# Mirroring the tokens' Gram matrix on TensorE: lower blocks turned out of the rows above, in a fused attention and mixture-of-experts kernel

## The chip, the cores and the metric

The kernel runs on all 8 cores of one Trainium2 chip. Each core takes 4 of the 32 images and shares nothing with the others. The metric is the device time in microseconds of the slowest core. Most executions agree within 0.3%.

## The reference, cut to what matters

Per image `x` is 128 channels by 1024 positions, in float32.

```python
h = group_norm(x)                                   # 32 groups
q, k, v = split(qkv_w @ h + qkv_b)
x = x + proj_w @ (v @ softmax(q.T @ k * scale).T) + proj_b
t = tokens(x)                                       # 1024 tokens of 128 values

xn0 = layer_norm(t)
xn = xn0 / (norm(xn0) + EPS)
scores = xn @ xn.T                                  # the Gram matrix, 1024 x 1024, symmetric
weights = softmax(scores * scores)                  # rows
t = t + weights @ xn0

f = layer_norm(t)
t = t + shared_expert(f) + top_2_of_8_experts(f)    # hidden width 64 each
```

The change is in the `scores` and `weights` of the second attention. Since the Gram matrix is symmetric and every entry is at most 1 in size, the kernel takes exp(s*s) without subtracting a row maximum, so the matrix of exponentials is symmetric too; the rows are divided by their sums after the multiplication with `xn0`.

## The kernel before, in words

Tokens are cut into T = 8 tiles of 128 (P = 128). Matrix products that need float32 accuracy are made of three products of float32r parts, high times high, high times low and low times high (`three`, and `three_wide`, which makes a 128x1024 result in two halves of 512 columns, six matmuls in all). Others are plain float32 matmuls of 128 columns, each of which appears in the profile as two MATMUL records. A transpose by TensorE against `ident` is one record.

PSUM holds three slots of 128x1024 (`slots`) that all stages share in the order of the list `USES`: use number i takes slot i mod 3 and, in `fill`, waits until the use three places earlier has been read. Two more banks, `total`, accumulate the outputs in the order of `SUMS`. Each engine runs one list of calls, written out by hand in the order in which a planner put them; the four images overlap, so while image n is in one stage, image n+1 is in the stage before.

The stages of an image that the change touches or moves:

- `gram(n, t)` on TensorE makes row tile t of the Gram matrix, 128x1024, with `three_wide`: six matmuls of 512 columns.
- `exp1(n, t)` on ScalarE squares the slot into `e1[:, t, :]`, which frees the slot, then takes the exponential in place, with the row sums going to `e1_rows`. It waits until `context_tile(n-1, t)` has read the old `e1[:, t, :]`.
- `context_tile(n, t)` on TensorE multiplies `e1[:, t, :]` with the normalised tokens, 8 float32 matmuls (16 records), accumulating over t; `invert_rows` and `add_context` on VectorE finish it.
- `turn_normed2`, `route`, `shared`, `turn_combine`, `expert(n, k, q)` and `down(n, k, q)` are the mixture of experts: `route` (16 matmuls of 16 columns) needs `normed2_hi` on ScalarE and `normed2_lo` on VectorE of what `turn_normed2` turned. `pick_experts` and `combine_picks` on VectorE make the combine weights; `turn_combine` turns them, ScalarE copies them out, and they go to memory (`spread_store`) and come back spread over partitions (`spread_load`, 8 DMAs of 256 KB an image). `gated` on VectorE multiplies gate and up. `weigh(n, 0, q)` on GpSimd and `weigh(n, 1, q)` on VectorE multiply with the combine weights once their `spread_load` has landed. `down(n, k, q)` waits for `weigh(n, k, q)`; the one with q = 0 first adds the shared expert (8 records of L989).
- `store_result(n, k)`, 256 KB, follows `write_result(n, k)` on VectorE; it is in the same queue (SyncE's) as the loads.
- At the start the folding of the weights (`fold_queries`, `fold_values`) and the group means of image 0 share TensorE with a few `warm_up` matmuls.

Of the kernel before, what the change touches and what calls it, by code (L numbers as in the profile page):

```python
# [14 lines left out]
P = 128  # L15
# [14 lines left out]
SLOTS = 3  # L30
USES = [
    ("groups", 0), ("fold_queries", 0), ("fold_values", 0), ("query", 0), ("value", 0), (("scores", 0), 0),
    (("scores", 1), 0), (("scores", 2), 0), (("turned", 0), 0), (("scores", 3), 0), (("turned", 1), 0),
    (("turned", 2), 0), ("groups", 1), (("turned", 3), 0), (("scores", 4), 0), (("scores", 5), 0), (("scores", 6), 0),
    (("turned", 4), 0), (("scores", 7), 0), (("turned", 5), 0), ("query", 1), (("turned", 6), 0), (("turned", 7), 0),
    (("scores", 0), 1), (("scores", 1), 1), (("scores", 2), 1), (("scores", 3), 1), ("attended", 0),
    (("scores", 4), 1), ("value", 1), (("scores", 5), 1), ("groups", 2), (("scores", 6), 1), (("scores", 7), 1),
    ("cosine", 0), ("query", 2), (("gram", 0), 0), (("scores", 0), 2), (("scores", 1), 2), (("scores", 2), 2),
    (("gram", 1), 0), (("scores", 3), 2), (("gram", 2), 0), (("scores", 4), 2), (("gram", 3), 0), ("attended", 1),
    (("scores", 5), 2), (("gram", 4), 0), ("value", 2), (("gram", 5), 0), (("gram", 6), 0), (("scores", 6), 2),  # L40
    (("scores", 7), 2), ("groups", 3), (("gram", 7), 0), ("query", 3), ("normed2", 0), ("cosine", 1), ("router", 0),
    ("shared", 0), ("combine", 0), ("attended", 2), (("expert", 0, 0), 0), (("expert", 0, 1), 0),
    (("expert", 0, 2), 0), (("expert", 0, 3), 0), (("expert", 1, 0), 0), ("value", 3), (("expert", 1, 1), 0),
    (("expert", 1, 2), 0), (("gram", 0), 1), (("expert", 1, 3), 0), (("scores", 0), 3), (("scores", 1), 3),
    (("scores", 2), 3), (("gram", 1), 1), (("scores", 3), 3), (("gram", 2), 1), (("gram", 3), 1), (("gram", 4), 1),
    (("scores", 4), 3), (("gram", 5), 1), (("scores", 5), 3), (("gram", 6), 1), (("scores", 6), 3),
    (("scores", 7), 3), (("gram", 7), 1), ("cosine", 2), ("normed2", 1), ("router", 1), ("shared", 1), ("combine", 1),
    ("attended", 3), (("expert", 0, 0), 1), (("expert", 0, 1), 1), (("expert", 0, 2), 1), (("expert", 0, 3), 1),
    (("expert", 1, 0), 1), (("gram", 0), 2), (("expert", 1, 1), 1), (("gram", 1), 2), (("expert", 1, 2), 1),
    (("expert", 1, 3), 1), (("gram", 2), 2), (("gram", 3), 2), (("gram", 4), 2), (("gram", 5), 2), (("gram", 6), 2),  # L50
    (("gram", 7), 2), ("cosine", 3), (("gram", 0), 3), (("gram", 1), 3), (("gram", 2), 3), (("gram", 3), 3),
    (("gram", 4), 3), ("normed2", 2), (("gram", 5), 3), ("router", 2), (("gram", 6), 3), (("gram", 7), 3),
    ("shared", 2), (("expert", 0, 0), 2), ("combine", 2), (("expert", 0, 1), 2), (("expert", 0, 2), 2),
    (("expert", 0, 3), 2), (("expert", 1, 0), 2), (("expert", 1, 1), 2), (("expert", 1, 2), 2), (("expert", 1, 3), 2),
    ("normed2", 3), ("router", 3), ("shared", 3), ("combine", 3), (("expert", 0, 0), 3), (("expert", 0, 1), 3),
    (("expert", 0, 2), 3), (("expert", 0, 3), 3), (("expert", 1, 0), 3), (("expert", 1, 1), 3), (("expert", 1, 2), 3),
    (("expert", 1, 3), 3),
]
# [13 lines left out]
def build(nc, x, x_tokens, gn_w, gn_b, qkv_w, qkv_b, proj_w, proj_b, router, s_gate, s_up, s_down, w_gate, w_up, w_down,  # L72
          scratch, out):
    ctx = ExitStack()
    with ctx:
# [353 lines left out]
        def _(eng):  # L429
# [89 lines left out]
            for i in range(0, 4):  # L519
                weigh(3, 0, i)  # L520
# [1292 lines left out]
```

## Time and profile before

| | |
|---|---|
| median of 3 runs | 359.12 us (358.77 to 359.19) |
| span of the profiled execution, slowest core (core 0) | 355.6 us (8 cores: 354.6 to 355.6) |
| what lies around that span, by the median | 3.5 us |
| TensorE busy | 343.2 us, 97% |
| VectorE, ScalarE, GpSimd busy | 226.8, 180.0, 59.2 us |
| mean granted TensorE clock, by core | 0.990 to 0.995 |
| DMA | 29.0 MB, mean 82 GB/s |

The profiled execution's own time is its span of 355.6 us and what lies around it; no time of it outside the span is given, so the medians stand for it. Busy time of TensorE is the union of modelled intervals: a matmul of 512 columns is shown as 390 ns long while the next starts 230 ns after it. What one costs is read from starts, not from durations.

### The profile page before, as it was taken

To read this page: it belongs to the slowest core of one execution; us is meant where nothing else is said; L and a number is where in the kernel's file an instruction comes from. 1 tells how busy PE (TensorE), PEld (TensorE's weight loads), DVE (VectorE), ACT (ScalarE), POOL (GpSimd) and SP (SyncE) were. 2 spreads that over 40 slices of the span, in tenths; PEclk is the share of its full clock that TensorE was granted. 3 is DMA by queue.
4 is the path that set the end of the run, shared out by engine and by line. 5 is a ranking of instruction groups with operands and counts; after the bars stand their busy time and mean duration, and the time that the engine had idled before them with its cause. 6 is when DMAs were issued, how large, how long until landed. Compare 5 with 4: busy or idle time off the path is not lost.

```text
span 355.6 us, 6187 instructions; the slowest of 8 cores (354.6 to 355.6 us)
## 1 busy us (share of the span) xinstructions
PE 343.2 (97%) x2301; PEld 308.8 (87%) x2301; DVE 226.8 (64%) x593; ACT 180.0 (51%) x260; POOL 59.2 (17%) x56
## 2 busy tenths in 40 slices
PE   5799999999999999999999999999999999999996
PEld 4679989788898999888899999888899999888785
DVE  2576489988896886757748286645632635578543
ACT  1466762465776515336785312349865767234320
POOL 2300000330205410025120010031300100250050
PEclk9899999999999999999999998999999999999999
DMA  5320105565555352081154535052100000730281
GB/s 148 103 63 2 62 1 132 120 131 132 131 117 130 71 125 45 8 212 24 41 153 91 118 70 125 6 155 83 60 2 0 3 0 2 154 85 31 45 220 65
DMA packets 27630, 29.02 MB, mean 82 GB/s; under 512 B 7184, under 2 KB 20944, under 8 KB 27600
## 3 DMA queue, kind: packets, MB, share of 16 engines
q1 hardware_dynamic: 22912, 24.10, 27.8%
q10 hardware_dynamic: 4688, 4.53, 5.0%
q8 instruction: 18, 0.29, 0.4%
q14 instruction: 12, 0.10, 0.1%
HBM read 13.80 MB, written 2.23 MB: 45 GB/s over the span
## 4 chain that ended last, share of the span: by engine, by line
PE 86%; SPq 4%; DVE 3%; DMA 3%; ACT 2%; issue 1%; ACTq 1%; DVEq 0%
PE total L939 16%; PE total L894 13%; PE slot L820 8%; PE slot L821 8%; PE total L993 8%; PE slot L823 8%; PE slot L814 5%; PE slot L816 5%; PE slot L815 5%; SPq L347 4%; PE total L989 2%; DMA proj_b_rows<-in_L_conv_proj_b 2%; PE slot L904 2%; PE slot L961 1%; PE slot L963 1%; PE slot L867 1%
## 5 line engine op out<-in xcount | busy, mean ns | idle before, releaser
L894 PE MATMUL total<-e0T,values 128*128 128x128 f32 x512 | 62.9, 280 | 1.0 <-ACT values L534 0.5
L894 PEld LDWEIGHTS total<-e0T,values 128*128 128x128 f32 x512 | 61.2, 195 | 2.8 <-issue 0.8
L939 PEld LDWEIGHTS total<-x,e 128*128 128x128 f32 x512 | 59.7, 192 | 1.1
L939 PE MATMUL total<-x,e 128*128 128x128 f32 x512 | 60.2, 275 | 0.0
L1261 DVE TENSOR_REDUCE negmax<-slot 128x1 f32<-128x1024 f32 x32 | 38.9, 1221 | 18.9 <-PE slot L823 18.2
L554 ACT ACTIVATE e<-slot,negmax 128x1024 f32<-128x1024 f32 x32 | 35.6, 1113 | 25.3 <-DVE negmax L1261 16.0
L578 ACT ACTIVATE e<-slot 128x1024 f32<-128x1024 f32 x32 | 32.6, 1018 | 22.0 <-PE slot L823 21.0
L604 ACT ACTIVATE silu<-slot 128x512 f32<-128x512 f32 x32 | 19.2, 599 | 38.1 <-PE slot L816 35.9
L454 POOL TENSOR_TENSOR e0T<-e0T 128x512 f32<-128x512 f32 x16 | 21.4, 1359 | 101.2 <-DMA e0T<-combine_scratch 100.9
L580 ACT ACTIVATE e<-e 128x1024 f32<-128x1024 f32 x32 | 33.9, 1060 | 0.9
L1340 DVE TENSOR_TENSOR e0T<-silu,slot 128x512 f32<-128x512 f32 x32 | 21.9, 684 | 19.0 <-ACT silu L604 18.8
L1269 DVE STREAM_TRANSPOSE blocks<-e 128x1024 f32<-128x1024 f32 x24 | 29.5, 1233 | 5.3 <-DMA e0T<-blocks 4.2
L993 PE MATMUL total<-routed_down,e0T 128*128 128x128 f32 x256 | 32.4, 278 | 0.0
L993 PEld LDWEIGHTS total<-routed_down,e0T 128*128 128x128 f32 x256 | 30.6, 191 | 1.6
L820 PE MATMUL slot<-h_hi,u_hi 128*128 128x512 f32 x64 | 26.5, 415 | 1.1 <-DVE u_lo L1327 0.7
L821 PE MATMUL slot<-h_lo,u_hi 128*128 128x512 f32 x64 | 25.1, 392 | 0.0
L481 POOL TENSOR_TENSOR ln_pow<-ln_base,exponents 128x16 f32<-128x16 f32 x4 | 11.6, 2909 | 52.0 <-DVE ln_base L1504 52.0
L820 PE MATMUL slot<-cos_hi 128*128 128x512 f32 x48 | 20.0, 418 | 0.0
L823 PE MATMUL slot<-h_hi,u_lo 128*128 128x512 f32 x64 | 19.8, 391 | 0.0
L821 PE MATMUL slot<-cos_lo,cos_hi 128*128 128x512 f32 x48 | 18.8, 393 | 0.0
L461 POOL TENSOR_TENSOR imageT<-imageT,vp_bias_rows 128x1024 f32<-128x1024 f32 x4 | 9.6, 2396 | 44.9 <-DMA imageT<-in_x_tokens 41.4
L1302 DVE SCALAR_TENSOR_TENSOR tokens<-total,e_rrows,tokens 128x128 f32<-128x128 f32 x32 | 8.7, 343 | 12.0 <-PE total L939 12.0
(175 smaller groups left out, 594.5 us busy)
## 6 DMA issues: line engine op xcount, KB each, us to landing
e0T<-blocks SPq DMA_DIRECT2D x160, 64.0 KB, 2.0
e0T<-combine_scratch SPq DMA_DIRECT2D x24, 256.0 KB, 6.5
image<-in_x SPq DMA_DIRECT2D x8, 256.0 KB, 3.9
imageT<-in_x_tokens SPq DMA_DIRECT2D x4, 512.0 KB, 4.5
e0T<-blocks ACTq DMA_DIRECT2D x32, 64.0 KB, 2.1
out<-tokens SPq DMA_DIRECT2D x8, 256.0 KB, 2.0
e0T<-combine_scratch ACTq DMA_DIRECT2D x8, 256.0 KB, 4.6
e<-in_L_ffn_W_gate SPq DMA_DIRECT2D x1, 256.0 KB, 4.4
```

The costliest lines, as they stand in the source:

```text
L554: eng.activation(e0[:, t % 2, :], whole(slot), ACT.Exp, bias=negmax[:, t:t + 1], accum_out=den[:, t:t + 1]).then_inc(slot_read[slot], 1)
L578: eng.activation(e1[:, t, :], whole(slot), ACT.Square).then_inc(slot_read[slot], 1)
L580: eng.activation(e1[:, t, :], e1[:, t, :], ACT.Exp, accum_out=e1_rows[:, n % 2, t:t + 1])\
L820: eng.matmul(slots[slot][:, k, :], a_hi, b_hi[:, cols(k)], start=True, stop=False)
L821: eng.matmul(slots[slot][:, k, :], a_hi, b_lo[:, cols(k)], start=False, stop=False)
L823: last = eng.matmul(slots[slot][:, k, :], a_lo, b_hi[:, cols(k)], start=False, stop=True)
L894: last = eng.matmul(total[k][:, tile(j)].rearrange("p (a j) -> p a j", a=QUADS), values[:, m, :], exps[:, m], start=(m == 0), stop=(m == T ...
L939: last = eng.matmul(total[k][:, tile(j)], e1[:, t, tile(i)], x1[n % 2][:, t, :], start=(t == 0 and j == 0), stop=(t == T - 1 and j == TK - ...
L993: last = eng.matmul(total[k][:, tile(j)], hidden[:, q, tile(k * TK + j)], routed_down[:, q, :], start=False, stop=(q == Q - 1 and j == TK ...
L1261: eng.tensor_reduce(negmax[:, t:t + 1], whole(slot), AX.X, ALU.max, negate=True).then_inc(max_done, 1)
L1269: eng.transpose(blocks[:, pair % 2, :, half, :].rearrange("p c (m j) -> p m c j", j=32), e0[:, t % 2, :].rearrange("p (m c i) -> p m c i", ...
L1340: eng.tensor_tensor(hidden[:, q, cols(k)], silu[:, slot, :], slots[slot][:, 1, :], ALU.mult)\
```

## The change

In row tile t only the columns from `MIRRORED[t] * 128` on are computed: 8, 8, 6, 6, 4, 4, 2 and 2 blocks of 128 columns, with three matmuls for each half of 512 that is touched, 512 or 256 columns wide. The blocks to the left of the diagonal pair are turned by TensorE out of the rows of exponentials above, `e1[:, i, tile(t)]`, into the same slot: 0, 0, 2, 2, 4, 4, 6 and 6 transposes. They wait until `exp1` of all rows above the pair is done. `exp1` then copies the turned part into `e1` (an ACTIVATE with row sums of its own), and squares and exponentiates only the rest. `invert_rows` adds the two row sums first; `clear_mirror_sums` sets those of tiles 0 and 1 to zero once. Every engine's order and the order of the slots are new.

```diff
+MIRRORED = [0, 0, 2, 2, 4, 4, 6, 6]
...
             def exp1(n, t):
...
-                eng.activation(e1[:, t, :], whole(slot), ACT.Square).then_inc(slot_read[slot], 1)
+                own = slice(MIRRORED[t] * P, N)
+                if MIRRORED[t] > 0:
+                    turned = slice(0, MIRRORED[t] * P)
+                    eng.activation(e1[:, t, turned], whole(slot)[:, turned], ACT.Copy,
+                                   accum_out=e1_rows[:, n % 2, 1, t:t + 1])
+                eng.activation(e1[:, t, own], whole(slot)[:, own], ACT.Square).then_inc(slot_read[slot], 1)
                 eng.wait_ge(slot_read[slot], before + 1)
-                eng.activation(e1[:, t, :], e1[:, t, :], ACT.Exp, accum_out=e1_rows[:, n % 2, t:t + 1])\
+                eng.activation(e1[:, t, own], e1[:, t, own], ACT.Exp, accum_out=e1_rows[:, n % 2, 0, t:t + 1])\
                    .then_inc(e1_done, 1)
...
             def gram(n, t):
...
-                three_wide(slot, hi[:, tile(t)], lo[:, tile(t)], hi, lo).then_inc(slot_filled[slot], 1)
+                own = MIRRORED[t] * P
+                parts = [(k, max(own - k * CHUNK, 0)) for k in range(K) if own < (k + 1) * CHUNK]
+                for k, left in parts:
+                    dst, part = slots[slot][:, k, left:], slice(k * CHUNK + left, (k + 1) * CHUNK)
+                    eng.matmul(dst, hi[:, tile(t)], hi[:, part], start=True, stop=False)
+                    eng.matmul(dst, hi[:, tile(t)], lo[:, part], start=False, stop=False)
+                for k, left in parts:
+                    dst, part = slots[slot][:, k, left:], slice(k * CHUNK + left, (k + 1) * CHUNK)
+                    last = eng.matmul(dst, lo[:, tile(t)], hi[:, part], start=False, stop=True)
+                if MIRRORED[t] > 0:
+                    eng.wait_ge(e1_done, n * T + MIRRORED[t])
+                for i in range(MIRRORED[t]):
+                    last = eng.transpose(slots[slot][:, i // TK, tile(i % TK)], e1[:, i, tile(t)], ident[:, :])
+                last.then_inc(slot_filled[slot], 1)
...
             def invert_rows(n):
                 eng.wait_ge(e1_done, T * (n + 1))
-                eng.reciprocal(e1_rrows[:, :], e1_rows[:, n % 2, :]).then_inc(rrows_done, 1)
+                eng.tensor_tensor(e1_sums[:, :], e1_rows[:, n % 2, 0, :], e1_rows[:, n % 2, 1, :], ALU.add)\
+                   .then_inc(rows_summed, 1)
+                eng.wait_ge(rows_summed, n + 1)
+                eng.reciprocal(e1_rrows[:, :], e1_sums[:, :]).then_inc(rrows_done, 1)
```

Of the new orders, the parts that the prediction speaks of. TensorE, at the start, around the router, in image 2's and 3's Gram stages and at the end:

```diff
             warm_up(9)
+            fold_queries()
             group_means(0)
-            fold_queries()
-            fold_values()
             warm_up(2)
             warm_up(1)
+            fold_values()
...
-            turn_cosine(2, 1)
...
             turn_normed2(1)
+            turn_cosine(2, 1)
             attend(3, 4)
             route(1)
...
             gram(2, 3)
             context_tile(2, 0)
+            gram(2, 4)
+            gram(2, 5)
             context_tile(2, 1)
+            context_tile(2, 2)
+            gram(2, 6)
+            gram(2, 7)
...
             down(2, 0, 0)
             turn_normed2(3)
+            for i in range(1, 4):
+                down(2, 0, i)
             route(3)
+            down(2, 1, 0)
             shared(3)
+            down(2, 1, 1)
+            down(2, 1, 2)
+            expert(3, 0, 0)
+            down(2, 1, 3)
             turn_combine(3)
-            for i in range(0, 4):
+            for i in range(1, 4):
                 expert(3, 0, i)
-            for i in range(0, 3):
-                expert(3, 1, i)
+            expert(3, 1, 0)
+            expert(3, 1, 1)
             down(3, 0, 0)
+            down(3, 0, 1)
+            expert(3, 1, 2)
+            down(3, 0, 2)
             expert(3, 1, 3)
-            for i in range(1, 4):
-                down(3, 0, i)
+            down(3, 0, 3)
             for i in range(0, 4):
                 down(3, 1, i)
```

SyncE's queue, at the start and at the end, and VectorE at the end:

```diff
             load_image(0)
             load_group()
+            load_image(1)
             load_tokens(0)
-            load_image(1)
+            load_image(2)
             load_experts()
...
+            spread_store(3)
             store_result(2, 0)
-            spread_store(3)
             spread_load(3, 0, 0)
+            store_result(2, 1)
             spread_load(3, 0, 1)
             spread_load(3, 1, 0)
             spread_load(3, 1, 1)
-            store_result(2, 1)
...
             combine_picks(3)
+            shared_gated(3)
+            gated(3, 0, 0)
             write_result(2, 1)
-            shared_gated(3)
```

## Rows read from the trace of the kernel before

**Rows 1.** The page's part 1 (busy us, share, instructions) and part 4 (chain by engine).

```profile
PE 343.2 (97%) x2301; PEld 308.8 (87%) x2301; DVE 226.8 (64%) x593; ACT 180.0 (51%) x260; POOL 59.2 (17%) x56
...
PE 86%; SPq 4%; DVE 3%; DMA 3%; ACT 2%; issue 1%; ACTq 1%; DVEq 0%
```

**Rows 2.** Waits of TensorE: who for whom, us in total, times, longest.

```profile
PE slot L961 <- DVE x_lo L1321: 1.2, 2, 0.6
...
PEld slot L814 <- DVE shared_hidden L1334: 1.0, 1, 1.0
```

**Rows 3.** Timeline of TensorE: start of gram(0, 2), and of the scores behind it.

```profile
89.61 0.39 PE L820 MATMUL slot<-cos_hi 128*128 128x512 f32 x1
...
90.98 0.39 PE L820 MATMUL slot<-h_hi,u_hi 128*128 128x512 f32 x1
```

**Rows 4.** Timeline of TensorE: transposes among 128-column matmuls, and around 512-column ones.

```profile
132.83 0.93 PE L950 MATMUL slot<-ident,normed 128*128 128x128 f32 x7
133.59 1.95 PE L894 MATMUL total<-e0T,values 128*128 128x128 f32 x16
...
97.33 0.60 PE L912 MATMUL slot<-ident,attended 128*128 128x128 f32 x4
...
99.17 0.60 PE L912 MATMUL slot<-ident,attended 128*128 128x128 f32 x4
```

**Rows 5.** Timeline of TensorE: first of the router's 16 matmuls, and what follows them.

```profile
136.17 0.26 PE L961 MATMUL slot<-router_parts,x_hi 128*128 128x16 f32 x1
...
137.96 2.03 PE L894 MATMUL total<-e0T,values 128*128 128x128 f32 x16
```

**Rows 6.** Groups of ScalarE by form: busy, mean ns of one, idle before.

```profile
L580 ACT ACTIVATE e<-e 128x1024 f32<-128x1024 f32 x32 | 33.9, 1060 | 0.9
L578 ACT ACTIVATE e<-slot 128x1024 f32<-128x1024 f32 x32 | 32.6, 1018 | 22.0 <-PE slot L823 21.0 <-issue 0.8
...
L580 ACT ACTIVATION_READ_ACCUMULATOR e<-e 128x1 f32 x32 | 6.0, 187 | 0.0
...
L534 ACT ACTIVATE attended<-total 128x512 f32<-128x512 f32 x8 | 4.8, 596 | 8.5 <-PE total L894 5.5 <-issue 3.0
```

**Rows 7.** Stretches: length, busy PE, PEld, DVE, ACT, POOL; clock; DMA share, GB/s.

```profile
20.00:45.00 25.00, 24.78 (x175) 22.35 (x174) 15.83 (x31) 18.46 (x25) 0.56 (x1) 1.00 0.11 33
84.90:126.00 41.10, 41.10 (x286) 37.69 (x285) 34.06 (x88) 26.67 (x41) 10.98 (x6) 1.00 0.49 113
157.00:205.00 48.00, 48.00 (x313) 42.76 (x313) 29.40 (x53) 29.45 (x44) 9.42 (x5) 1.00 0.41 96
235.00:275.00 40.00, 40.00 (x276) 36.13 (x275) 16.37 (x54) 28.92 (x38) 7.84 (x5) 1.00 0.17 53
...
219.00:224.00 5.00, 5.00 (x27) 4.68 (x26) 3.97 (x18) 2.04 (x3) 0.00 (x0) 0.67 0.09 21
```

**Rows 8.** Timeline of the last stage: turn_combine(3), store, loads, weighing, the last down.

```profile
330.46 0.27 PE L980 MATMUL slot<-ident,combine 128*128 128x128 f32 x1
...
332.94 5.82 SPq L327 DMA_DIRECT2D e0T<-combine_scratch  x8
...
340.14 5.00 POOL L454 TENSOR_TENSOR e0T<-e0T 128x512 f32<-128x512 f32 x4 [19.95 <-DMA e0T<-combine_scratch]
...
348.07 1.29 DVE L1347 TENSOR_TENSOR e0T<-e0T 128x512 f32<-128x512 f32 x2 [0.89 <-DMA e0T<-combine_scratch]
348.59 3.84 PE L993 MATMUL total<-routed_down,e0T 128*128 128x128 f32 x32
```

**Rows 9.** The same for image 2: loads issued, first weighing.

```profile
303.06 3.88 SPq L327 DMA_DIRECT2D e0T<-combine_scratch  x6
...
308.19 1.30 POOL L454 TENSOR_TENSOR e0T<-e0T 128x512 f32<-128x512 f32 x1 [25.23 <-DMA e0T<-combine_scratch]
```

**Rows 10.** One stretch inside the last loads, columns as in Rows 7.

```profile
343.00:344.00 1.00, 1.00 (x8) 0.90 (x7) 0.00 (x0) 0.00 (x0) 1.00 (x2) 1.00 0.96 242
```

**Rows 11.** Timeline of the start: the second half of image 0 lands.

```profile
6.96 0.69 DVE L1431 BATCH_NORM_STATS2 gn_stats<-image 128x6 f32<-128x512 f32 x1 [0.76 <-DMA image<-in_x]
```

More of the change, by code:

```diff
@@ L35 @@
[L35 to L54, printed above, removed]
@@ L55 @@
-    ("normed2", 3), ("router", 3), ("shared", 3), ("combine", 3), (("expert", 0, 0), 3), (("expert", 0, 1), 3),
-    (("expert", 0, 2), 3), (("expert", 0, 3), 3), (("expert", 1, 0), 3), (("expert", 1, 1), 3), (("expert", 1, 2), 3),
+    (("turned", 2), 0), (("turned", 3), 0), ("groups", 1), (("scores", 4), 0), (("scores", 5), 0),
+    (("scores", 6), 0), (("turned", 4), 0), (("scores", 7), 0), (("turned", 5), 0), ("query", 1),
+    (("turned", 6), 0), (("turned", 7), 0), (("scores", 0), 1), (("scores", 1), 1), (("scores", 2), 1),
@@ new lines @@
+    ("query", 3), ("normed2", 0), ("cosine", 1), ("router", 0), ("shared", 0), ("combine", 0), ("attended", 2),
+    (("expert", 0, 0), 0), (("expert", 0, 1), 0), (("expert", 0, 2), 0), (("expert", 0, 3), 0),
+    (("expert", 1, 0), 0), ("value", 3), (("expert", 1, 1), 0), (("expert", 1, 2), 0), (("expert", 1, 3), 0),
+    (("gram", 0), 1), (("scores", 0), 3), (("scores", 1), 3), (("gram", 1), 1), (("scores", 2), 3),
+    (("scores", 3), 3), (("gram", 2), 1), (("gram", 3), 1), (("scores", 4), 3), (("gram", 4), 1), (("gram", 5), 1),
@@ new lines @@
+    (("scores", 5), 3), (("gram", 6), 1), (("scores", 6), 3), (("gram", 7), 1), (("scores", 7), 3), ("cosine", 2),
+    ("normed2", 1), ("router", 1), ("shared", 1), ("combine", 1), ("attended", 3), (("expert", 0, 0), 1),
+    (("expert", 0, 1), 1), (("expert", 0, 2), 1), (("expert", 0, 3), 1), (("expert", 1, 0), 1), (("gram", 0), 2),
+    (("expert", 1, 1), 1), (("gram", 1), 2), (("expert", 1, 2), 1), (("gram", 2), 2), (("expert", 1, 3), 1),
+    (("gram", 3), 2), (("gram", 4), 2), (("gram", 5), 2), (("gram", 6), 2), (("gram", 7), 2), ("cosine", 3),
@@ L57 @@
+    (("expert", 0, 3), 3), (("expert", 1, 0), 3), (("expert", 1, 1), 3), (("expert", 1, 2), 3),
     (("expert", 1, 3), 3),
@@ L1017, in _ @@
             attend(0, 0)
+            turn_weights(3)
             group_means(1)
-            turn_weights(3)
-            for i in range(4, 7):
-                scores(0, i)
+            scores(0, 4)
+            scores(0, 5)
             attend(0, 1)
+            scores(0, 6)
             turn_weights(4)
```

412 lines of the change are left out of this document (208 added, 204 removed).

## The prediction

> **What bounds the kernel.** I read part 1 of the page and the chain that ended last first: TensorE is busy 97% of the span and 86% of the chain [rows 1]. So work taken off TensorE shortens the time unless a wait takes its place. Then the waits: TensorE's own are small, 1.2 us in total in front of the router (for `normed2_lo`) and 1.0 us in front of an expert (for `shared_gated`) [rows 2]. The ends of matmuls are modelled, so prices come from starts on the timeline. Last the stretches of the three Gram stages: there ScalarE is busy 26.7 of 41.1, 29.5 of 48.0 and 28.9 of 40.0 us [rows 7]. It is the second engine to look at, since the change makes TensorE wait for it. The sum is made against the profiled span of 355.6 us; the median of the runs is 3.5 us more (359.12), and I subtract from that.
>
> **Work removed.** `gram(0, 2)` starts at 89.61 and the scores behind it at 90.98 [rows 3]: 1.37 us for six matmuls of 512 columns, 0.228 each. The change leaves out 24 of 64 blocks an image, in three products: 9216 columns, 18 matmuls' worth, 4.11 us; four images, 16.4 us.
>
> **Work added on TensorE.** 24 transposes an image. Seven transposes start at 132.83 and what follows at 133.59 [rows 4]: 0.109 us each. Between 512-column groups it is a little more: from 97.33 to 99.17 lie four transposes and a three-wide group, 1.84 us, less 1.37 leaves 0.47 for four [rows 4]. I take 0.110 each and 0.03 for each of the 24 tiles that have them: 96 x 0.110 + 24 x 0.03 = 11.3 us. They turn 128x128 float32 tiles out of SBUF, the same form as in the rows.
>
> **256-column matmuls.** 48 of them (tiles 2, 3, 6, 7: three each, four images). The trace has 512 columns at 0.228 and 16 columns at (137.96 - 136.17) / 16 = 0.112 [rows 5], so a matmul with its weight load never costs below 0.112. Half of 0.228 is 0.114. Bounds: 0.112, and 0.228 if a narrow float32r matmul were no cheaper than a wide one. I take 0.121, near the half, since cost fell with columns between the rows: +0.3 us against the half; the upper bound would be +5.5.
>
> Net on TensorE: -16.4 + 11.3 + 0.3 = -4.8 us.
>
> **ScalarE.** Before, an `exp1` is 1.018 + 1.060 + 0.187 = 2.27 us [rows 6]. An ACTIVATE out of PSUM takes 0.596 for 512 columns and 1.018 for 1024 [rows 6], so about 0.17 + 0.82 per 1000 columns: 0.39 for 256, 0.81 for 768. Copy, its accumulator read, square, exponential and read make 2.42 us in tiles 2 and 3, 2.21 in 4 and 5, 2.00 in 6 and 7. An image gets 0.3 us cheaper; ScalarE is neither relieved nor loaded. VectorE gets four 128x8 additions and a memset, hidden: it is idle 36% of the time [rows 1], and `add_context` waits for the last context tile anyway.
>
> **The new wait.** `gram(n, 2)`, `(n, 4)` and `(n, 6)` stand on TensorE until `exp1` of the tile before is done; everything behind them in TensorE's list stands too. I worked through the new lists with the prices above. Tightest places: image 0, tile 4: behind `gram(0, 3)` lie `attend(1, 7)` 1.8, turns 0.9, scores 1.4, own part 0.7 = 4.8; ScalarE needs 1.8 (`attend` ends) + 0.6 + 2.4 = 4.8. Image 1, tile 6: from the end of `gram(1, 4)`, TensorE 0.9 + 1.1 + 1.8 + 1.4 + 0.4 = 5.6; ScalarE 2.2 + 1.2 + 2.2 = 5.6. Image 2, tile 4: TensorE 1.8 + 0.7 = 2.5 behind `gram(2, 3)`; ScalarE 2.4. All within 0.3 us of a tie, the other nine looser by 0.7 us and more. I put 0.6 us for all twelve; below, 0; above, 3.
>
> **Waits removed.** `route(3)` gets a third `down` (0.9 us) as cover: its 0.6 goes. `route(1)` gets four transposes: -0.4. `shared(3)` stands earlier before the expert that reuses its slot: -0.5. Sum -1.5, all from the waits of rows 2; bounds 0 and -2.2.
>
> **The start.** The 512 KB of `load_tokens(0)` go behind `load_image(1)`, so they no longer share the DMA engines with the first loads. The second half of image 0 is read at 6.96 [rows 11] and the group norm chain hangs on it. `fold_queries` moves into TensorE's wait for that chain. `fold_values` moves behind the warm-up, but still ends before `h_lo` is made. I take -0.3; bounds -1 and +1 (fold late, or the clock low for longer).
>
> **The tail.** Here a transfer is close behind TensorE. Before, `turn_combine(3)` is at 330.46, the loads are issued at 332.94, the first lands for GpSimd at 340.14, 9.7 us after the turn; the last at 348.07, 17.6 us after it [rows 8]. TensorE has 8 experts (1.40 each) and 8 `down` behind the turn, 21 us with its stall, and never waits for a load. The change puts `expert(3, 0, 0)` ahead of the turn and `down(3, 0, 0)` after five more experts instead of seven: its routed part is reached 5 x 1.4 + 1.1 = 8.1 us after the turn, while the first weighed tile is there at 9.7 + 1.3 = 11.0. For image 2 the first load landed 5.1 us after issue, not 7.2 [rows 8, 9]; then it would be 8.9. So 0.8 to 2.9 us of waiting. Also `store_result(2, 1)`, 256 KB, now goes between the loads; at 240 GB/s [rows 10] that puts 1.1 us on the last landing: 18.7, plus 0.7 weighing and two `down` of 0.9 = 21.2, or later where VectorE does `write_result(3, 0)` first. TensorE alone would end 19.7 us after the turn. I take the end at 22.0, i.e. +2.3 us; bounds +1.1 and +3.2.
>
> **Sum.** -4.8 + 0.6 - 1.5 - 0.3 + 2.3 = -3.7 us: 359.1 - 3.7 = 355.4 us. With the bounds: low, all waits gone and the tail short: -4.8 - 2.2 - 1 + 1.1 = -6.9, 352.2; high, -4.8 + 3 + 0 + 1 + 3.2 = +2.4, all mishaps together. The likely case's own range is 353.3 to 357.3.
>
> **Rivals.**
>
> *The tail does not wait.* The loads land as early as their cover needs. For it: image 2's 5.1 us; against: the loads of image 3 are all issued in one row and share the engines. It gives 355.4 - 2.3 = 353.1.
>
> *The tail or the start is worse.* The tail at its bound (+0.9), the start at its (+1.3) : 357.6.
>
> *The 256-column matmuls cost as much as 512.* No row between 16 and 512 columns speaks for or against; +5.1 on the forecast, 360.5, slower than before.
>
> *TensorE waits for ScalarE* (the other side as well). Mechanism: the twelve waits for `e1_done`. ScalarE does two `exp1`, 4.2 to 4.8 us, between two of them, plus scores' exponentials in images 0 and 1 and table loads in image 2. If each wait costs 0.35 us more than I put, 12 x 0.35 = 4.2 us and the gain is gone; at 0.5 each it is 361.4. Against: ScalarE has 14, 18 and 11 us free in the three stretches [rows 7].
>
> *The clock.* Around the router of image 1 the granted clock is 0.67 over 5 us, that is in part at 1.2 GHz instead of 2.4; before it TensorE had a small wait and the 16-column matmuls [rows 7]. That is 1.65 us of full speed lost. If the stretches with transposes did this once more in each Gram stage, 4 x 1.65 = +6.6 us, 362.0; from three on the gain is gone. Against: from 20 to 45 us TensorE runs 64 transposes, up to 16 in a row, at 1.00 [rows 7], a denser mix than the new Gram tiles.
>
> The Trainium skill, in "TensorE: Matmul & The Clock Gate", Part 4: PE-mode transpose, says that transposes do not count as activity for the clock as matmuls do, and that full rate does not engage for them. By that rule the last rival would be the likely one. The trace disagrees for transposes mixed with matmuls: 64 of them in 25 us at 1.00 [rows 7], so the sum keeps full speed.
>
> **Chances.** Forecast 0.62; tail without wait 0.12; tail or start worse 0.10; waits for ScalarE 0.08; narrow matmuls 0.04; clock 0.04. The range 352.8 to 358.0 takes in the first three and leaves out the last three and the edges, some 0.2. What can be told from no change here is about 0.2%, 0.7 us. Faster by more than that: the first three nearly whole and a part of the fourth, 0.85; the same 0.06 (waits of about 3 us more); slower 0.09 from the last three.
>
> **What would show it.** The Gram matmuls: 96 of 512 columns where there were 192, and 48 of 256 columns with starts 0.12 apart; 96 transposes with starts 0.11 apart. ScalarE's busy time within 2 us of 180. Waits of TensorE for `e1` below 1 us in total. The wait in front of the router of image 3 gone. At the end a wait of TensorE at L993 for GpSimd's or VectorE's weighing of 1 to 3 us. It is wrong if that tail wait is absent or above 4 us, if 256-column starts are 0.2 apart, or if TensorE waits for `exp1` for more than 3 us.

## The result and the profile after

The changed kernel is slower. Its median is 371.58 us against 359.12, and the ratio of its runs to those of the kernel before is 1.034 (95% interval 1.030 to 1.039). The forecast was 355.4 us with a range to 358.0. Runs in which one half of the chip was disturbed are left out of all ratios and of the medians under Experiments, but for e1, whose four runs are all taken.

The page, parts 1 and 4, of the slowest core (2), to hold against [rows 1]:

```profile
PE 343.4 (93%) x2349; PEld 311.2 (84%) x2349; DVE 234.8 (63%) x598; ACT 172.7 (47%) x308; POOL 58.2 (16%) x56
...
PE 61%; issue 13%; DVE 13%; SPq 5%; POOL 4%; DMA 1%; ACT 1%; ACTq 1%; POOLq 0%; DVEq 0%
```

TensorE's share of the chain fell from 86% to 61%. VectorE has 13% of it and GpSimd 4%, so TensorE is held up by other engines, and another 13% is "issue", time in which the profile shows no cause. The cores, which lay within 1.0 us of each other before, have come apart, with lower clocks on the long ones:

```profile
core 1: 356.1 us, clock 0.990
core 2: 369.9 us, clock 0.977
core 3: 369.2 us, clock 0.977
...
core 7: 359.0 us, clock 0.990
```

TensorE's waits on core 2 (who for whom, us in total, times, longest), to hold against [rows 2]:

```profile
PE total L1024 <- POOL e0T L460: 8.7, 6, 3.5
PE total L912 <- issue: 4.2, 2, 2.5
PE total L1032 <- POOL group_mean L452: 3.3, 1, 3.3
PE slot L981 <- DVE normed L1520: 2.5, 1, 2.5
PE slot L832 <- DVE h_lo L1514: 2.4, 1, 2.4
```

L1024 is `down`, waiting for GpSimd's weighing; L912 is `attend`; L981 is `turn_normed2`. (The 3.3 us for `group_mean` and the 2.4 us for `h_lo` are the start of the program. Before has the first too, and in place of the second several smaller waits.) `gram`'s transposes, L958, are not in the list: the wait that I counted as the new one is not where the time went. The largest single stalls, by what waited, are the `<-` entries of the timeline of TensorE:

```profile
127.04 3.17 PE L912 MATMUL total<-e0T,values 128*128 128x128 f32 x17 [2.53 <-issue]
...
209.94 7.38 PE L912 MATMUL total<-e0T,values 128*128 128x128 f32 x64 [1.64 <-issue]
219.84 1.80 PE L981 MATMUL slot<-ident,normed 128*128 128x128 f32 x8 [2.52 <-DVE normed L1520]
...
247.47 2.08 PE L1024 MATMUL total<-routed_down,e0T 128*128 128x128 f32 x8 [3.51 <-POOL e0T L460]
...
350.77 2.38 PE L1024 MATMUL total<-routed_down,e0T 128*128 128x128 f32 x16 [1.37 <-POOL e0T L460]
...
356.81 2.08 PE L1024 MATMUL total<-routed_down,e0T 128*128 128x128 f32 x8 [2.27 <-POOL e0T L460]
```

Now the work itself. `gram(0, 2)`, to hold against [rows 3], is cut to three matmuls of 256 columns, three of 512 and two transposes:

```profile
91.17 0.28 PE L950 MATMUL slot<-cos_hi 128*128 128x256 f32 x1
91.29 0.28 PE L951 MATMUL slot<-cos_lo,cos_hi 128*128 128x256 f32 x1
91.41 0.40 PE L950 MATMUL slot<-cos_hi 128*128 128x512 f32 x1
...
92.22 0.38 PE L958 MATMUL slot<-ident,e 128*128 128x128 f32 x2
92.44 1.95 PE L912 MATMUL total<-e0T,values 128*128 128x128 f32 x16
```

256 columns cost 0.12 us, 512 cost 0.23 and two transposes 0.22, as forecast; the tile takes 1.27 us in place of 1.37. What the sum lacked: the first wide matmul behind a 128-column one costs 0.08 more (99.46 to 99.77, 0.31 against 0.23). I had allowed 0.03 a tile.

The granted clock around the stalls (length, busy PE, PEld, DVE, ACT, POOL; clock; DMA share, GB/s):

```profile
124.00:127.90 3.90, 1.37 (x11) 0.97 (x10) 3.87 (x14) 1.11 (x1) 0.00 (x0) 1.00 0.32 69
127.90:131.30 3.40, 3.40 (x19) 3.40 (x18) 3.16 (x17) 0.00 (x0) 0.57 (x1) 0.50 0.51 114
...
243.00:247.40 4.40, 0.95 (x8) 0.76 (x7) 0.69 (x1) 4.35 (x6) 1.25 (x2) 1.00 1.04 225
247.40:250.80 3.40, 3.33 (x12) 3.04 (x13) 1.62 (x4) 0.82 (x1) 3.40 (x4) 0.50 0.39 96
```

In the first line of each pair TensorE stands for most of the stretch; in the second it runs at 1.2 GHz instead of 2.4. Core 2 has five such slow stretches, of 3.4 us each (11.9, 127.9, 220.1, 247.4 and 356.6); the kernel before has two on its slowest core (10.6 and 218.9). Each costs another 1.7 us, so a stall of 2.5 us with such a stretch behind it is really one of about 4. Not every stall has one behind it: `attend(2, 0)` stands 2.3 to 2.7 us on all eight cores, and a slow stretch follows on five of them, not on cores 1, 5 and 7. The eight cores have two to five slow stretches each in the change, before one or two, the end of the program left out. The transposes are not the cause:

```profile
90.00:118.00 28.00, 28.00 (x214) 26.14 (x213) 23.98 (x61) 18.49 (x40) 5.80 (x3) 1.00 0.54 132
```

That stretch has all of image 0's turned tiles and runs at 1.00, like 175 to 208 (image 1) and 255 to 300 (image 2 and half of image 3). So the rule of the Trainium skill weighed above ("TensorE: Matmul & The Clock Gate", Part 4: PE-mode transpose) does not decide here: transposes mixed with matmuls cost no clock in these 106 us.

### The profile page after: what moved, and what is told of

It is laid out like the page before. It is cut to its first block, busy times and chain, and to the rows that moved or that the text cites. A ratio compares the mean times of both kernels' runs of the same rounds, so it can differ in the third digit from the quotient of the medians.

```text
span 369.9 us, 6337 instructions; the slowest of 8 cores (356.1 to 369.9 us)
## 1 busy us (share of the span) xinstructions
PE 343.4 (93%) x2349; PEld 311.2 (84%) x2349; DVE 234.8 (63%) x598; ACT 172.7 (47%) x308; POOL 58.2 (16%) x56
## 4 chain that ended last, share of the span: by engine, by line
PE 61%; issue 13%; DVE 13%; SPq 5%; POOL 4%; DMA 1%; ACT 1%; ACTq 1%; POOLq 0%; DVEq 0%
PE total L970 11%; PE total L912 10%; PE total L1024 7%; SPq L352 5%; PE slot L838 3%; PE slot L839 3%; PE slot L841 3%; POOL e0T L460 3%; DVE blocks L1307 2%; PE slot L958 2%; PE slot L950 2%; PE slot L951 2%; PE slot L954 2%; DVE negmax L1299 2%; PE slot L832 2%
## 5 line engine op out<-in xcount | busy, mean ns | idle before, releaser
L912 PE MATMUL total<-e0T,values 128*128 128x128 f32 x512 | 63.6, 282 | 4.5 <-issue 4.2
L912 PEld LDWEIGHTS total<-e0T,values 128*128 128x128 f32 x512 | 61.9, 198 | 6.8 <-issue 5.9
L970 PEld LDWEIGHTS total<-x,e 128*128 128x128 f32 x512 | 58.9, 192 | 0.6
L1024 PE MATMUL total<-routed_down,e0T 128*128 128x128 f32 x256 | 35.2, 289 | 8.8 <-POOL e0T L460 8.7
L1024 PEld LDWEIGHTS total<-routed_down,e0T 128*128 128x128 f32 x256 | 32.4, 200 | 11.6 <-POOL e0T L460 10.4
L593 ACT ACTIVATE e<-e 128x1024 f32<-128x1024 f32 (+3 forms) x32 | 23.6, 738 | 0.9
L591 ACT ACTIVATE e<-slot 128x1024 f32<-128x1024 f32 (+3 forms) x32 | 22.3, 698 | 3.2 <-PE slot L954 3.2
L1385 DVE TENSOR_TENSOR e0T<-e0T 128x512 f32<-128x512 f32 x16 | 12.4, 787 | 13.3 <-DMA e0T<-combine_scratch 13.0
L589 ACT ACTIVATE e<-slot 128x256 f32<-128x256 f32 (+2 forms) x24 | 14.1, 590 | 13.5 <-PE slot L958 13.4
L494 POOL TENSOR_TENSOR ln_rstd<-ln_base,exponents 128x8 f32<-128x8 f32 x4 | 6.6, 1642 | 75.6 <-DVE ln_base L1573 75.6
L838 PEld LDWEIGHTS slot<-h_hi,u_hi 128*128 128x128 f32 x64 | 12.1, 189 | 4.2 <-DVE u_lo L1365 0.8
L832 PE MATMUL slot<-x_hi,gate_hi 128*128 128x512 f32 x32 | 14.8, 464 | 0.0
```

The costliest lines, as they stand in the source:

```text
L591: eng.activation(e1[:, t, own], whole(slot)[:, own], ACT.Square).then_inc(slot_read[slot], 1)
L593: eng.activation(e1[:, t, own], e1[:, t, own], ACT.Exp, accum_out=e1_rows[:, n % 2, 0, t:t + 1])\
L838: eng.matmul(slots[slot][:, k, :], a_hi, b_hi[:, cols(k)], start=True, stop=False)
L912: last = eng.matmul(total[k][:, tile(j)].rearrange("p (a j) -> p a j", a=QUADS), values[:, m, :], exps[:, m], start=(m == 0), stop=(m == T ...
L970: last = eng.matmul(total[k][:, tile(j)], e1[:, t, tile(i)], x1[n % 2][:, t, :], start=(t == 0 and j == 0), stop=(t == T - 1 and j == TK - ...
L1024: last = eng.matmul(total[k][:, tile(j)], hidden[:, q, tile(k * TK + j)], routed_down[:, q, :], start=False, stop=(q == Q - 1 and j == TK ...
```

## Experiments

The runs ask four things. Is the mirroring worth what was forecast? What does it need of the order? Which part of the new orders loses the time? Does a kernel that keeps the one and drops the other beat both? The kernel before was timed in every group of runs: its medians were 358.46 (e1 to e4), 358.95 (e5 to e8), 358.90 (e9, e10) and 359.51 us (e11). Ratios are to it.

**e1: the new orders, nothing mirrored.** In the changed kernel:

```diff
-MIRRORED = [0, 0, 2, 2, 4, 4, 6, 6]
+MIRRORED = [0] * T
```

> The kernel after with nothing mirrored: every Gram tile is computed in full with three_wide's six matmuls, nothing is turned, ScalarE squares and exponentiates the whole tile as before; all engines' new orders stay. Theory A (the new orders cost the time: waits for the combine loads, VectorE held up beside GpSimd, the clock dropping behind each wait; the mirroring itself saves TensorE some 4.8 us): 372 to 378 us, that is after plus up to 5 us. Theory B (the mirroring costs the time, by waits of TensorE for exp1 or dear narrow matmuls): 358 to 362 us.

Measured: 377.32 us (375.66 to 379.82). Against the change's 371.58 that is 5.7 us more. There is no ratio for it, and the runs of either kernel lie up to 4.5 us apart, so the 5.7 us are uncertain by some 3 us (an estimate from that scatter). So mirroring gains about 6 us within the new orders, and the new orders alone lose some 18 (12.5 + 5.7); the accounts by core further down bear both out. Its trace has the same waits in the same places:

```profile
PE total L1024 <- POOL e0T L460: 8.1, 4, 3.7
...
PE slot L981 <- DVE normed L1520: 2.5, 1, 2.5
```

**e2: mirrored, in the orders of before.** The new `gram`, `exp1`, `invert_rows` and `clear_mirror_sums` in the kernel before; no call is moved.

```diff
+MIRRORED = [0, 0, 2, 2, 4, 4, 6, 6]
...
             channel_moments(0)
+            clear_mirror_sums()
```

> The kernel before with the mirroring alone: its gram, exp1, invert_rows and the clearing of the mirrored sums, every engine's order as before. Theory A: 353 to 358 us, a gain of 1 to 6 us, with TensorE's waits for e1 small. Theory B: 368 to 373 us, most of what after loses, with TensorE waiting at the transposes.

Measured: 366.46 us, ratio 1.023 (1.010 to 1.035). The time lies between the two ranges; of the mechanisms it is theory B's. So the mirroring alone doesn't bring the gain either. Here the wait for `e1_done` is real:

```profile
PE slot L951 <- ACT e L591: 8.9, 6, 2.4
```

Six waits, 8.9 us on the slowest core, at the transposes (L951 here) of `gram(0, 2)`, `(0, 6)`, `(1, 4)`, `(2, 4)`, `(2, 6)` and `(3, 2)`, the same on every core. On core 5, `gram(1, 4)` ends its own part at 176.7 and turns at 179.21:

```profile
176.45 0.40 PE L947 MATMUL slot<-cos_hi,cos_lo 128*128 128x512 f32 x1
179.21 0.66 PE L951 MATMUL slot<-ident,e 128*128 128x128 f32 x4 [2.36 <-ACT e L591]
```

In the old lists two to four Gram tiles stand in a row, and ScalarE is one tile behind. The mirroring needs other work between `gram(n, t-1)` and `gram(n, t)`.

**e3: GpSimd's order back.** In the changed kernel `bias_tokens(2)` and `(3)`, one addition over 128x1024 each, go ahead of the norm steps again:

```diff
+            bias_tokens(2)
-            group_rstd(3)
             ln1_powers(1)
+            group_rstd(3)
             h_lo_half(3, 0)
             h_lo_half(3, 1)
-            bias_tokens(2)
...
+            bias_tokens(3)
             ln2_powers(1)
-            bias_tokens(3)
```

> The kernel after with one engine's list changed: GpSimd does bias_tokens(2) ahead of ln1_powers(1) and bias_tokens(3) ahead of ln2_powers(1), as before. In after these two additions of 2.4 us run while VectorE makes cosT of image 1 and normed of image 1; VectorE's eight operations take 5.1 and 4.2 us there instead of 2.1, and TensorE then waits 2.5 us ahead of attend(2, 0) and 2.5 us ahead of turn_normed2(1). Theory A: both waits fall below 1 us, and the low clock behind them with them: 364 to 369 us. Theory B: unchanged, 370 to 373.

Measured: 373.50 us, ratio 1.041 (1.033 to 1.049). One half came as expected: the wait before `turn_normed2(1)` fell from 2.52 to 0.18 us. The other half missed. `attend(2, 0)` still waits, on core 1:

```profile
127.60 3.67 PE L912 MATMUL total<-e0T,values 128*128 128x128 f32 x18 [2.87 <-issue]
```

The addition now lies over another VectorE instruction of the same chain, 128x8 elements, that takes 0.17 us elsewhere:

```profile
111.77 2.20 DVE L1540 SCALAR_TENSOR_TENSOR ln_base<-ln_diff,ln_base 128x8 f32<-128x8 f32 x1
```

and `h_exact(3)`, ahead of `cosine_tokens(1)` in VectorE's new list, waits 1.93 us for a `group_rstd(3)` that GpSimd now makes later. Moving GpSimd's calls alone moves the stall.

**e4: the last stage back.** All engines' lists from `context_tile(3, 7)` on, and the slots of image 3, as before:

```diff
-            for i in range(1, 4):
-                down(2, 0, i)
-            route(3)
-            down(2, 1, 0)
-            shared(3)
...
+            down(2, 0, 1)
+            down(2, 0, 2)
+            route(3)
+            down(2, 0, 3)
+            shared(3)
```

> The kernel after with the last stage of every engine in the order of before (from the experts of image 2 on: turn_combine(3) ahead of all experts of image 3, seven of them ahead of down(3, 0, 0), the store of the result behind the loads). Theory A: from turn_combine(3) to the end 22 us as before, instead of 21 to 25 us by core; the slowest core 367 to 370 us. Theory B: unchanged, 370 to 373.

Measured: 367.47 us, ratio 1.023 (1.014 to 1.032): 1.2% of before's time or 4 us better than the change. The tail's waits are gone, the other places keep theirs:

```profile
PE total L1022 <- POOL e0T L459: 4.4, 2, 3.2
PE total L910 <- issue: 3.8, 2, 2.6
```

**e5: the transfers back.** `load_tokens(3)` behind the four `spread_load` of image 0, ScalarE's `spread_load(1, 0, 1)` behind `gate_silu(1, 0, 3)`, the stores of image 2 around the loads of image 3 as before:

```diff
             spread_store(0)
-            load_tokens(3)
             spread_load(0, 0, 0)
...
             gate_silu(1, 0, 0)
-            spread_load(1, 0, 1)
             for i in range(1, 4):
                 gate_silu(1, 0, i)
+            spread_load(1, 0, 1)
```

> The kernel after with three transfers put back behind the loads of the combine weights, compute lists untouched: load_tokens(3) (512 KB) behind the loads of image 0, ScalarE's load (1, 0, 1) behind the four gate_silu of image 1, the results of image 2 behind the loads of image 3. Theory A1 (transfers started ahead of or together with the loads delay the first landing, and down waits for it): GpSimd's first weighing 5 to 7.5 us behind the first load's issue in images 0 and 1 (after: 6 to 10), TensorE's waits at the down of images 0, 1 and 3 smaller by 5 us in total; 365 to 368 us. Theory A2 (the landing is late for other reasons): no change, 370 to 373.

Measured: 366.77 us, ratio 1.021 (1.016 to 1.026), 1.3% or nearly 5 us better than the change. The mechanism shows in the loads of image 1. The change, core 2, where SyncE and ScalarE issue together:

```profile
236.05 1.28 SPq L332 DMA_DIRECT2D e0T<-combine_scratch  x2
...
236.06 1.56 ACTq L660 DMA_DIRECT2D e0T<-combine_scratch  x2
...
246.15 5.41 POOL L460 TENSOR_TENSOR e0T<-e0T 128x512 f32<-128x512 f32 x4 [28.24 <-DMA e0T<-combine_scratch]
```

The kernel of e5, core 6, where ScalarE issues 4.1 us later:

```profile
236.26 1.27 SPq L332 DMA_DIRECT2D e0T<-combine_scratch  x2
...
240.41 3.16 ACTq L660 DMA_DIRECT2D e0T<-combine_scratch  x4
...
242.89 2.50 POOL L460 TENSOR_TENSOR e0T<-e0T 128x512 f32<-128x512 f32 x2 [24.63 <-DMA e0T<-combine_scratch]
```

The first weighing starts 10.1 us after the first issue in the one and 6.6 in the other. Over the eight cores it is 7.2 to 10.1 in the change, 5.2 to 7.5 in e5 and 5.1 to 7.3 before. Two transfers side by side delay the one that is needed first; TensorE's 3.51 us before `down(1, 0, 0)` are gone on this core (0.7 and 1.0 us are left on two others).

**e6: VectorE's order back too.** e3, and VectorE's list between `row_max(2, 5)` and `add_context(0, 0)` as before, `cosine_tokens(2)` ahead of `row_max(3, 5)` again, `load_tokens(2)` ahead of two block moves:

```diff
+            channel_moments(3)
+            transpose_blocks(2, 4)
             ln1_stats_half(1, 0)
-            transpose_blocks(2, 4)
-            row_max(2, 6)
             ln1_stats_half(1, 1)
+            row_max(2, 6)
...
-            group_scale(3)
-            h_exact(3)
             transpose_blocks(2, 6)
+            group_scale(3)
             cosine_tokens(1)
+            h_exact(3)
             invert_rows(0)
...
             row_max(3, 7)
-            cosine_tokens(2)
             invert_rows(1)
```

> The kernel after with GpSimd's additions back (as the run before), and with VectorE's list back in two places: between row_max(2, 5) and add_context(0, 0) (channel_moments(3) early, cosine_tokens(1) ahead of h_exact(3)), and cosine_tokens(2) ahead of row_max(3, 5) instead of behind row_max(3, 7); load_tokens(2) is issued three places earlier. Theory A3 (attend(2, 0) and attend(3, 0) stand until add_context of the image before has emptied the sums, and VectorE comes to it late by 2 to 3 us because of what the new list puts ahead): the waits of 2.5 to 3.0 and 1 to 2 us ahead of the two attends fall below 0.7 each; 366 to 370 us. Rival (the context tiles themselves end late): waits stay, 371 to 374.

Measured: 363.54 us, ratio 1.011 (1.007 to 1.016), 2.3% or 8 us better than the change, below the range of theory A3, and the largest of the three repairs. The waits before `attend(2, 0)`, `attend(3, 0)` and `turn_normed2(1)` are gone; those for GpSimd's weighing stay:

```profile
PE total L1024 <- POOL e0T L460: 5.1, 4, 2.2
```

**e7: all of e3 to e6 together.** The mirroring and TensorE's new lists up to the last stage stay.

> The kernel after with all four repairs: last stage, transfers, VectorE and GpSimd as before; TensorE's list, ScalarE's and the mirroring otherwise as after. If the waits found account for the loss: 354 to 359 us. If more is lost in what stays of the new orders: 362 us and above.

Measured: 357.15 us, ratio 0.994 (0.991 to 0.997): faster than the kernel before, by a little more than the noise. By ratios the three repairs (e4, e5, e6) each alone give 1.2, 1.3 and 2.3% of before's time; together they give 4.0% (14 us), where the sum would be 4.8%. Each of these figures is uncertain by 0.5 to 1 point, and e4 and e5 both put the stores of image 2 back, so the shortfall needs no cause of its own.

**e8 and e10: the orders of before, only Gram tiles moved.** The kernel of e2 with `gram`, `scores`, `context_tile` and `down` interchanged locally on TensorE, and ScalarE's list and the slots to match. VectorE, GpSimd and the queues keep their order. Two of the places:

```diff
             gram(0, 5)
-            gram(0, 6)
             scores(2, 6)
-            scores(2, 7)
             context_tile(0, 2)
+            gram(0, 6)
+            scores(2, 7)
...
-            gram(2, 3)
             down(1, 1, 3)
-            for i in range(4, 8):
-                gram(2, i)
+            gram(2, 3)
             context_tile(2, 0)
+            gram(2, 4)
+            gram(2, 5)
             context_tile(2, 1)
```

> The mirroring in the orders of before, with only those Gram tiles moved whose transposes waited for exp1 in the mirror-only run (0.4, 1.8, 2.5, 1.1, 2.6 and 1.5 us at tiles (0,2), (0,6), (1,4), (2,4), (2,6) and (3,2)): scores(2, 6) and context_tile(0, 2) ahead of (0, 6), scores(3, 4) and a down ahead of (1, 4), context tiles between the pairs of images 2 and 3. If those waits are what eats the 4.8 us saved: waits below 2 us in all, 352 to 357 us, below before. If the waits come from ScalarE's rate and only move: 361 us and above.

e8 gave 358.79 and 359.13 us, above the 352 to 357 of its first theory though the waits went as that theory has it, and too few runs for a ratio. So the same kernel was timed again:

> The same kernel as e8, timed again for a ratio. Theory A: TensorE's net gain of 5.7 us less 2 to 3 us of waits that this order has and before has not (turn_normed2(2) 1.1, transposes 0.7, clock 1 us): 356 to 358, ratio 0.992 to 0.998. Rival B (beside the GpSimd and VectorE loads of this order the cores drift apart as in the kernel of the change, and the slowest core decides): spans of the eight cores 5 us apart or more, ratio 1.000 or above.

Measured (e10): 357.68 us, ratio 0.9975 (0.9946 to 1.0003), about 9 us better than e2 by moving calls alone, and not to be told from the kernel before. The spans of the cores are 351.9 to 355.3, so they stay together, against rival B. The 8.9 us at the transposes have become, on the slowest core of e8:

```profile
PE slot L976 <- DVE normed L1516: 1.1, 2, 0.9
...
PE slot L953 <- ACT e L591: 0.5, 1, 0.5
```

**e9: cover for the waits that are left.** Small moves; those that count:

```diff
-            load_tokens(0)
             load_image(1)
+            load_tokens(0)
+            load_image(2)
             load_experts()
-            load_image(2)
...
-            turn_cosine(2, 1)
             attend(3, 2)
             attend(3, 3)
             turn_normed2(1)
+            turn_cosine(2, 1)
...
-            turn_normed2(2)
             context_tile(3, 2)
+            turn_normed2(2)
             gram(3, 5)
+            context_tile(3, 3)
             route(2)
...
-            route(3)
             down(2, 0, 3)
+            route(3)
```

> The kernel of e8 (mirroring in the order of before, with the Gram tiles moved locally) with the small waits that its trace still shows covered: the loads and foldings of the start in the order of the change (image 1 ahead of the tokens, fold_queries ahead of the group means, fold_values behind the warm-up), scores(1, 6) ahead of attend(1, 0), turn_cosine(2, 1) behind turn_normed2(1), context_tile(3, 2) ahead of turn_normed2(2) and context_tile(3, 3) ahead of route(2), down(2, 0, 3) ahead of route(3). Theory A (the mirroring is worth 5 to 6 us of TensorE, and TensorE's time is its work plus its own waits): the waits of 0.67, 0.75, 1.1 and 0.75 us fall to under 0.3 each, the start's from about 2.3 to 2.6 less 0.5 to 1 by earlier loads; spans 348 to 353, 2 to 4 us below e8, ratio to before 0.982 to 0.992. Rival (a covered wait only moves: the engine behind, VectorE, is the one that is late, so the next dependent instruction waits instead): new waits of the same total turn up within 10 us behind the old places, and the spans stay within 1 us of e8's 350.6 to 357.0.

Measured: 363.39 us, ratio 1.012 (1.009 to 1.016): by the two ratios 1.5%, or 5 us, worse than e10. Both theories missed; a new wait of 2.9 to 5.3 us, by core, begins at 49 to 51 us:

```profile
55.84 0.50 PE L833 MATMUL slot<-h_hi,u_hi 128*128 128x512 f32 x1 [4.57 <-ACT e L558]
```

Followed back through ScalarE's wait for `negmax`, it starts in SyncE's queue and in VectorE's list. `load_image(2)` waits until image 1 has been used, and `load_experts`, copied behind it from the change, waits with it:

```profile
40.54 2.05 SPq L311 DMA_DIRECT2D image<-in_x  x2
42.64 0.43 SPq L284 DMA_DIRECT2D router_sb<-in_L_ffn_router  x1
```

```profile
51.06 0.16 DVE L1281 CAST router_high<-router_sb 128x8 fp32r<-128x8 f32 x1 [6.76 <-issue]
```

`split_weight(0)`, which reads `router_sb`, stands ahead of `row_max(1, 0)` in VectorE's list; in the change it stands behind `row_max(1, 3)`, so there the late load costs nothing. And the wait before `route(1)` grew from 0.59 to 1.07 us: ScalarE's list has `cosine_hi(2, 1)` ahead of `normed2_hi(1)`, so the later turn held both.

**e11: these two moves taken back.**

```diff
+            load_experts()
             load_image(2)
-            load_experts()
...
+            turn_cosine(2, 1)
             attend(3, 2)
             attend(3, 3)
             turn_normed2(1)
-            turn_cosine(2, 1)
```

> The kernel of e9 with two of its moves taken back: load_image(2) behind load_experts again, turn_cosine(2, 1) ahead of attend(3, 2) again. Theory A (e9 lost its time to two in-order queues: SyncE's held load_experts behind load_image(2) until 40.5 us, so split_weight(0) on VectorE stood until 51 and TensorE waited 4.9 us; ScalarE's held normed2_hi(1) behind cosine_hi(2, 1), so route(1) waited 1.24 us in place of 0.75): both waits go, the wait of 1.1 us before turn_normed2(2) and of 0.75 us before route(3) stay gone; spans 350 to 354, ratio to before 0.986 to 0.995, 1 to 3 us below e10's 358.8. Rival (what e9 lost is not in these queues but in the earlier loads of image 1, which disturb the start): the time stays above 361 us and the wait of about 5 us near 50 us stays.

Measured: 356.31 us (355.43 to 357.20), ratio 0.991 (0.988 to 0.994), spans 348.7 to 353.7. It beats both kernels, by 0.9% and, by the two ratios, by 4.1%. The page, slowest core:

```profile
PE 339.5 (96%) x2349; PEld 306.2 (87%) x2349; DVE 230.3 (65%) x598; ACT 173.7 (49%) x308; POOL 59.7 (17%) x56
```

## Why the prediction was wrong

*What it got right: the work.* TensorE's net of -4.8 us was about right: e1 gives -5.7 by the medians, and the counts of the two traces, priced at 0.2275, 0.121 and 0.1115 us, give -5.3. The numbers of matmuls and transposes, 0.12 us for 256 columns and 0.11 for a transpose came out. ScalarE's busy time is 172.7 us, outside the 2 us around 180 that I named (e1, without mirroring, has 179.5). The single durations came out; I added them up, while in the trace they overlap by about 0.1 us where one follows the other. ScalarE was on no path.

The traces also let the loss be added up. The stretch is from the start of the first `scores` to the start of the last `down`; the waits are TensorE's idle time before its instructions in it, the slow clock is half of each slow stretch in it, and what is left is TensorE's work (an estimate). In us, range over the eight cores, median for the work:

| kernel | stretch | waits | slow clock | work |
|---|---|---|---|---|
| before | 334.2 to 335.0 | 2.5 to 4.3 | 0 to 1.7 | 330.2 |
| the change | 337.1 to 348.6 | 8.8 to 16.8 | 3.4 to 6.8 | 324.7 |
| e1, orders alone | 343.7 to 352.4 | 9.6 to 14.2 | 1.7 to 8.5 | 330.6 |
| e2, mirroring alone | 338.7 to 344.8 | 11.6 to 12.7 | 1.7 to 6.8 | 325.7 |
| e11 | 329.4 to 332.6 | 3.6 to 5.7 | 0 to 1.7 | 326.4 |

On core 2 of the change the waits are 13.8 us more than on the slowest core before and the slow clock 5.1 us more, 18.9 in all, against 5.0 us less work. So the work fell by 4 to 6 us in every mirrored kernel, and the loss is waits of TensorE and the clock behind them.

*The waits for `exp1`.* I put 0.6 us with bounds of 0 and 3. In the change none shows, because TensorE comes late; once the stalls are gone `gram(1, 4)`, none of my tightest places, waits 0.9 us on every core (e6), and 0.9 to 1.3 us in all are left in e7 (cores 2 to 5). That is inside the bounds. The rival "TensorE waits for ScalarE" had the right mechanism for another kernel: in the old orders it costs 8.9 us (e2). That is why any reordering was needed.

*Waits removed.* `route` and the slot of `shared(3)` no longer show among TensorE's waits in the change. Right, but small, and on cores 0, 4, 5, 6 and 7 `turn_normed2(3)`, just ahead of `route(3)`, now waits 1.0 to 2.0 us for VectorE, which it did not before.

*The start.* I put -0.3 us with bounds of -1 and +1. Against the same core before, the first `scores` start 0.6 us later on core 2 and, by core, between 1.4 us earlier and 0.9 us later: no clear gain, and small.

*The tail.* I put +2.3 us. That was an end 22.0 us after `turn_combine(3)`, where TensorE alone would take 19.7. From the turn to the start of the last `down` it is 25.3 us on core 2 (341.05 to 366.33), and 20.6 to 25.3 by core, against 21.7 on every core before; as one expert of 1.4 us now stands ahead of the turn, that is 5.0 us more on core 2, outside my bound of +3.2. The wait before `down(3, 0, 0)`, 1.37 us, lies in the forecast 0.8 to 2.9 (by core 0.7 to 3.0). I missed the second one, 2.27 us, before `down(3, 0, 2)`, which only cores 2 and 4 have:

```profile
349.45 2.49 POOL L460 TENSOR_TENSOR e0T<-e0T 128x512 f32<-128x512 f32 x2 [18.80 <-DMA e0T<-combine_scratch]
355.50 2.48 POOL L460 TENSOR_TENSOR e0T<-e0T 128x512 f32<-128x512 f32 x2 [3.56 <-DMA e0T<-combine_scratch]
```

Before, GpSimd's four weighings of image 3 ran in one go on the slowest core [rows 8], or with a gap of 1.2 to 1.7 us in the middle; now a 256 KB store lies between the first pair's loads and the second's, and GpSimd stands 3.56 us before the second pair. I had charged the store 1.1 us, and only to the last landing. In e5, where the store is out of the way, this second wait is at most 0.3 us, but the first is still 0.6 to 3.1 us by core: the first weighing begins 7.6 to 10.1 us after the turn with the store or without, and before too, so that wait comes from TensorE's list. With the slow clock behind it, e4 puts the whole last stage at 4 us.

*The step that failed* is the part of the sum that stands for the new orders of the engines: I read the new lists only where TensorE meets `exp1`, the router, the start and the tail, and put the rest at nothing without a reason. The orders were put at +1.1 us in all (0.6 - 1.5 - 0.3 + 2.3) and cost some 18. What I had left out:

- Transfers put in front of, or beside, the loads of the combine weights in images 0 and 1 (`load_tokens(3)`; ScalarE's half issued together with SyncE's): nearly 5 us, with the tail's store in it (e5). For image 0 the first weighing came 6.2 to 9.7 us after the issue, before 5.3 to 7.3. Before `down(1, 0, 0)` TensorE then waits 0.6 to 3.5 us by core. I worked out such a transfer for image 3 alone.
- VectorE late for `add_context(0)`, so that `attend(2, 0)` finds `total` not yet emptied, and late for `turn_normed2(1)`: together with `attend(3, 0)` about 8 us with their slow clock (e6).
- A slow stretch of the clock behind many of the stalls, 1.7 us each, three more than before on core 2. The rival "clock" had the price right and the cause wrong: not the transposes but the waits.

The cores then came apart, because some of these waits hang on landings that differ from core to core, and because a slow stretch follows the same stall on one core and not on another; the slowest core decides. Before, TensorE had work in front of its need of them: the cores lay within 1.0 us although their first weighings of image 0 differ by 2.0.

What stays open: whether VectorE's list alone would bring the 8 us of e6. GpSimd's additions alone do not (e3 is no faster than the change), but the list was not put back without them. And why the same stall has a slow stretch behind it on one core and not on another.

## What to carry to other kernels

Removing work from the bounding engine and re-sorting every queue for it are two changes; cost and measure them apart. Here the first was worth some 5.7 us of TensorE's work and the second cost some 18. In orders close to those of before, about 3 us of the gain reach the time (e11: 0.991; without the cover, e10: 0.9975), since TensorE's work falls by 3.9 us there and its waits are about 1 us longer. Before moving a transfer, read what stands behind it in its queue and which load it will share the engines with, and count a stall of some 2 us on TensorE at its length plus, on a part of the cores, another 1.7 us of slow clock.

## What the runs showed of the hardware

A stall of TensorE and the clock behind it. In e2 `gram(1, 4)` stands 2.4 us on all eight cores, and a stretch of 3.4 us at 1.2 GHz follows on cores 0, 1 and 7 only; in the change `attend(2, 0)` stands 2.3 to 2.7 us on all eight, and it follows on five. In e9 a stall of 3.4 us on core 2 and one of 2.9 us on core 5 have none behind them. So the 1.7 us are a cost that falls on some cores of a run; the slowest core of each of these three runs is one of them.

VectorE can stand while GpSimd adds. `cosine_tokens(1)` in the change, here on core 2, is eight scalings of 128x128; the first line is its tile (min, median, max ns), the others are GpSimd and VectorE in the same time:

```profile
L1520 DVE TENSOR_SCALAR cosT<-tokens,ln_negmean,cos_scale x8: 335/338/2389, 119.4 to 124.2; 128x128 f32<-128x128 f32 x8
```

```profile
118.06 2.51 POOL L474 TENSOR_TENSOR h_lo<-h_full,h_hi 128x512 fp32r<-128x512 f32 x2 [0.84 <-ACT h_hi L627]
120.52 2.35 POOL L467 TENSOR_TENSOR imageT<-imageT,vp_bias_rows 128x1024 f32<-128x1024 f32 x1
```

```profile
118.23 1.13 DVE L1557 TENSOR_TENSOR cos_scale<-ln_pow,ln_rnorm 128x8 f32<-128x8 f32 x1
119.39 5.11 DVE L1520 TENSOR_SCALAR cosT<-tokens,ln_negmean,cos_scale 128x128 f32<-128x128 f32 x8
```

One scaling takes 2389 ns instead of 338, just the 2.35 us of GpSimd's `bias_tokens(2)`, and the `cos_scale` of 128x8 takes 1.13 instead of 0.17 us under an `h_lo` half. The eight take 5.11 us; before they took 2.14. Summed over a core, the VectorE instructions that lie beside a GpSimd one and take far longer than the median of their kind lose some 8 to 10 us in the change and 1 to 3 before (an estimate from the durations). The Trainium skill, "SBUF — State Buffer", section "SBUF: two separate sides", says that the two engines share a pair of ports under an exclusive lock which is held for a whole instruction, for some VectorE forms; the trace agrees, since each of the slow instructions ends within 0.1 us of the end of a GpSimd one: 119.36 and 119.34, 122.96 and 122.87 us. Where GpSimd's long additions fall is therefore part of VectorE's schedule.
